# A transformer layer on one core: weights and x on one DMA queue, the last store on another, other numbers of buffers, another order

## What was changed

- Wk is issued by SyncE behind Wq and in front of the second tile of x, in place of ScalarE's queue, where it stood ahead of the biases.
- The last store (`OUT_BY_DVE = [3]`) is issued by ScalarE at the end of its list, in place of SyncE.
- `PROBS` is 4 in place of 3. The fourth buffer lies where the turned weights `w_t` did, so its first use waits for the last v.
- `F_AHEAD` is 2 in place of 4.
- The warm-up matmuls ahead of the second turned x stand ahead of the third turned weight.
- The planner's table `FAVOUR` is replaced as a whole, `PATIENCE` is 400, 200, 400 and 200 for GpSimd, ScalarE, SyncE and VectorE in place of 100, 50, 50 and 100, the arrivals of inputs are other figures, and one `turn_stack` is reckoned at 405 ns in place of 250. So the order of the steps on every engine is another.

```diff
 PATIENCE = {
-    'gpsimd': 100, 'scalar': 50, 'stay': 500, 'sync': 50, 'tensor': 100, 'vector': 100,
+    'gpsimd': 400, 'scalar': 200, 'stay': 500, 'sync': 400, 'tensor': 100, 'vector': 200,
 }
 FAVOUR = {
-    'max': (160500, 7500, 49437, 9630, 64000, 20000, 100500, -500),
+    'max': (99500, -300, 5000, -1000, 10000, 2000, 437, 20000),
...
-F_AHEAD = 4
-
-WARM_UP = {("turn_w", 0): 8, ("turn_w", 1): 2, ("turn_xn", 1): 4, ("qk", 0): 2}
+F_AHEAD = 2
+
+WARM_UP = {("turn_w", 0): 8, ("turn_w", 1): 2, ("turn_w", 2): 4, ("qk", 0): 2}
...
-PROBS = 3
+PROBS = 4
...
-    arrivals = {"x_in": [3250, 5700, 7000, 7000, 9900, 9900, 9900, 9900], "w_in": [5200, 6000, 8100, 13500],
-                "bias_in": [5000], "rope_in": [10500, 13000], "bo_in": [15000], "mask_in": [11000]}
+    arrivals = {"x_in": [3200, 6000, 7000, 7000, 9900, 9900, 9900, 9900], "w_in": [4850, 5700, 8000, 13500],
+                "bias_in": [4500], "rope_in": [11000, 13000], "bo_in": [15000], "mask_in": [10600]}
...
-            p.add(("turn_stack", n), "tensor", 250.0, [("low_dve" if t in LOW_BY_DVE else "low", t), at("turn_stack", n - 1), ("mask_copy", 0)], banks=1)
+            p.add(("turn_stack", n), "tensor", 405.0, [("low_dve" if t in LOW_BY_DVE else "low", t), at("turn_stack", n - 1), ("mask_copy", 0)], banks=1)
...
             p.add(("exp", v, m), "scalar", 75.0 + 1.645 * (C - q0),
-                  [("score", v, m), flat([e[::2] for e in exps], first_pv, n - PROBS, "pv")], frees=("score", v, m))
+                  [("score", v, m), flat([e[::2] for e in exps], first_pv, n - PROBS, "pv"),
+                   ("v", T - 1) if n == PROBS - 1 else None], frees=("score", v, m))
...
+        probs_last = sb("probs_last", [P, G, C])
+        probs_of = [probs[:, i, :, :] for i in range(PROBS - 1)] + [probs_last[:, :, :]]
...
+        def store(engine, n):
+            t = 2 * n
+            engine.dma_start(out[0, t * P:(t + 2) * P, :].rearrange("(t p) e -> p t e", p=P),
+                             out_sb[:, n % 2, :, :]).then_inc(stored[n], 16)
...
             load_x(0)
             load_w(0)
+            load_w(1)
             load_x(1)
             load_x(2)
             load_w(2)
...
-                elif kind == "store":
-                    t = 2 * n
-                    if n in OUT_BY_DVE:
-                        sp.wait_ge(out_ready_dve, OUT_BY_DVE.index(n) + 1)
-                    else:
-                        sp.wait_ge(out_ready, n + 1)
-                    sp.dma_start(out[0, t * P:(t + 2) * P, :].rearrange("(t p) e -> p t e", p=P),
-                                 out_sb[:, n % 2, :, :]).then_inc(stored[n], 16)
+                elif kind == "store" and n not in OUT_BY_DVE:
+                    sp.wait_ge(out_ready, n + 1)
+                    store(sp, n)
...
             act.dma_start(ident_sb[:, :], ident).then_inc(ident_in, 16)
-            act.dma_start(w_in[:, 1, :, :], Wk.rearrange("(b p) e -> p b e", p=P)).then_inc(qkv_w_in[1], 16)
             for i, b in enumerate((bq, bk, bv)):
...
+                    if k == PROBS - 1 and pair == 0:
+                        act.wait_ge(v_done, T)
+                    nc.scalar.activation(probs_of[k % PROBS][:, 2 * pair:2 * pair + 2, q0:C],
                                          ps[:, b0:b1 + 1:b1 - b0, q0:C], ACT.Exp, scale=SCALE).then_inc(exp_done, 1)
...
+            for i, n in enumerate(OUT_BY_DVE):
+                act.wait_ge(out_ready_dve, i + 1)
+                store(act, n)
```

More of the change, by code:

```diff
@@ L26 @@
 PATIENCE = {
-    'gpsimd': 100, 'scalar': 50, 'stay': 500, 'sync': 50, 'tensor': 100, 'vector': 100,
+    'gpsimd': 400, 'scalar': 200, 'stay': 500, 'sync': 400, 'tensor': 100, 'vector': 200,
 }
 FAVOUR = {
[L30 to L55, removed]
-    'max': (160500, 7500, 49437, 9630, 64000, 20000, 100500, -500),
-    'mean': (-80000, -100500, -80000, -80000, -80000, 0, 3000, 3000),
-    'mean2': (-3250, 20000, 20000, 80000, 3000, -300, 10000, 40000),
@@ L59 @@
[L59 to L97, removed]
[3 rows of a table removed]
@@ L101 @@
[L101 to L104, removed]
[4 rows of a table removed]
-    'xn_copy': (-2000, 300, 3000, 10000, 10000, 10000, 10000, -10000),
-    'xn_low': (-10250, -40000, 300, -202250, 80000, -2000, -300, -300),
+    'attn_copy': (-750, 1000, 1000, 300, 1000, 1000, 1000, 15500),
@@ new lines @@
+    'attn_low': (300, 300, 300, 300, -80000, 80000, -10000, 80000),
+    'bias_high': (1000, 40000, -1000, -1000, 0, -1000, -1000, -1000),
+    'bias_in': (80000, -10000, -10000, -10000, -10000, -10000, -10000, 3000),
+    'bias_low': (51125, 3000, 3000, 3000, 3000, 20000, 20000, 20000),
+    'bo': (80000, -10000, 10000, 1000, 9500, 40000, 10000, 20000), 'bo_in': (-5000, 40000, 0, 0, 0, 0, 0, 0),
+    'check': (260, 5000, -875, -300, 40000, -7200, -15500, -40000),
+    'down': (-80000, 10000, -40000, 5000, 3000, -20000, -1300, 40000),
@@ new lines @@
+    'eps': (300, -20000, -150, 39500, -10000, 0, 11125, -10000),
+    'eps2': (24500, 300, 80000, -1000, -9500, -1000, -125, -80000),
+    'exp': (-1000, 1000, 1000, 1000, 5000, -750, -41125, 3000),
+    'exponent': (40000, -3000, 100, 5000, 1000, 5000, -300, 0),
+    'fh': (-10000, -10000, -10000, -5500, 40000, 20000, -80000, 5000),
+    'fl': (8000, -10000, -10000, -10000, -9900, -10000, 80000, -3000),
+    'fl_dve': (-80000, 5000, 80000, 80000, 300, 80000, 80000, -300),
+    'fuse': (10000, 1000, -1000, 0, 10000, 80000, 3000, 3000),
@@ new lines @@
+    'gate': (-20000, 98875, -10000, 10000, 10000, 20000, 78500, 3000),
+    'gated': (10000, -5000, 1000, 1000, 1000, -10000, -3000, 500),
+    'high': (-23500, -100000, 0, -5000, -5000, -5000, -5000, -300),
+    'low': (80500, 1000, 1000, -20000, 39500, -20000, 40000, -20000),
+    'low_dve': (-750, -1000, -800, -80000, -1000, -1000, 5000, -1000),
+    'magic': (-161000, 32000, -5000, 10000, -5000, -20000, -18700, -12000),
+    'mask': (80000, 80000, -3000, -300, -5000, -51100, 1250, 1000),
+    'mask_copy': (39500, 300, 300, 300, 300, 300, -1000, 5000),
@@ new lines @@
+    'mask_in': (1000, -10000, 80000, 80000, 5000, 5000, 0, 80000),
+    'max': (99500, -300, 5000, -1000, 10000, 2000, 437, 20000),
+    'mean': (0, 1380, -80000, 1000, 1000, 1000, 10000, 3000),
+    'mean2': (1000, 2000, 16000, 5000, 9500, 3000, -500, 300),
+    'neg': (-80000, 1000, 2500, 1000, 1000, -3000, 5000, -10000),
+    'norm': (-20000, 0, -3000, 0, 5000, 300, -40000, -40500),
+    'o_copy': (-80000, 12500, -80000, 20000, -10000, 1300, 40000, 40000),
+    'out': (-100000, 0, -10000, -40000, -40000, -40000, 3000, 3000),
@@ new lines @@
+    'out_dve': (40000, -40000, -40000, -3000, -3000, -3000, -3000, -10000),
+    'power': (-80000, -80000, 10000, 10000, -300, 0, 0, -300),
+    'power2': (3000, 3000, -80000, 3000, -40000, 1000, 1100, 1000),
+    'project': (300, -40000, -1000, -1000, 50250, -1000, 10000, 5000),
+    'pv': (-300, 1000, 1000, -1000, 1000, 5750, 300, -16000),
+    'qk': (-1000, 10000, 5000, -1000, 39500, 5000, 20000, -20000),
+    'qk_copy': (-3000, -300, -3750, -950, -99500, 20000, 24500, -300),
+    'qk_low': (10000, 9500, 80000, 1000, -5000, 4250, 875, 0),
@@ new lines @@
+    'raw': (-5000, 20000, 20000, 10000, -5000, -5000, -5000, 5000),
+    'resid': (-80000, -40000, 50000, 300, 40000, -313625, 0, -300),
+    'rope': (-20000, -10000, -3000, 5000, 80000, 40000, 350, 3000),
+    'rope_cos': (10000, -300, 3000, 0, 20000, 80000, 16000, 20000),
+    'rope_in': (-10000, -10000, -10000, -10000, -10000, -10000, -10000, -3000),
+    'rope_sum': (20000, 20000, 20000, 40000, 20000, -10000, 4250, 3000),
+    'round': (-3500, -20000, -20000, -20000, -20000, -40000, -300, -5000),
@@ new lines @@
+    'rounded': (-10000, 1000, -40000, 300, 5000, 5000, -39500, 80000),
+    'rounding_begins': (40000, 40000, 300, 300, 300, -20000, -20000, -3000),
+    'scaled': (80000, -20000, -1000, 20000, 20000, 1000, 2900, 1000),
+    'score': (867, 1000, -375, 800, 0, 20000, 3000, 40000),
+    'set_mask': (20000, -3000, 6312, 12750, -2359, 520, 740, 0),
+    'shift': (-3000, -50000, -51500, 1000, -750, 300, -800, 300),
+    'shift_copy': (-5000, -20000, 20000, 0, -3000, 40000, 0, -300),
+    'shift_in': (3000, 300, 5000, -40000, -3000, 20500, 80000, 40500),
@@ new lines @@
+    'stack_act': (5000, 3000, -300, 0, -3000, -10000, -1000, 10000),
+    'stack_dve': (20000, 1000, -12750, -3000, 5000, 32500, 5000, 40000),
+    'stats': (-20000, 80000, -24500, 25625, -900, -99500, -10000, -10000),
+    'stats2': (-80000, -80000, 80000, -40000, 24500, -3000, 0, -10000),
+    'store': (16500, -80000, -40000, -10000, -20000, -3000, -300, 5000),
+    'taken': (5000, 0, 5750, 1000, 20000, 80000, 80000, 16000),
+    'tanh': (-750, -1000, -1000, -1000, 10000, -80000, -1000, 300),
@@ new lines @@
+    'turn_attn': (3440, -1000, -20000, 5000, 0, 4500, 0, 0),
+    'turn_o': (-3000, -20000, 3000, -1000, -300, -1000, 1000, 3000),
+    'turn_stack': (10000, -20750, -7500, -20000, 10000, -600, -3100, -7937),
```

(21 more changed lines are left out.)

## The program it belongs to

```python
# x: (1, 1024, 256) float32; H = 16 heads of D = 16
def attn(x):                                  # x after a layernorm
    q = rope((x @ Wq.T + bq).reshape(b, s, 16, 16))
    k = rope((x @ Wk.T + bk).reshape(b, s, 16, 16))
    v = (x @ Wv.T + bv).reshape(b, s, 16, 16)
    scores = einsum('bqhd,bkhd->bhqk', q, k) / sqrt(16)
    a = softmax(where(causal, -inf, scores))
    return einsum('bhqk,bkhd->bqhd', a, v).reshape(b, s, 256) @ Wo.T + bo
def ffn(x):                                   # x after a layernorm, weights rounded to float8 e4m3fn
    gate = silu((x @ f8(gate_w)) * gate_scale)        # 256 -> 768
    up = (x @ f8(up_w)) * up_scale
    return ((gate * up) @ f8(down_w)) * down_scale    # 768 -> 256
x = x + attn(layernorm(x))
x = x + ffn(layernorm(x))
```

## Baseline

| | |
|---|---|
| median of 3 runs | 225.78 us (224.64 to 226.06) |
| the profiled execution | 226.35 us, span 224.4 us, mean granted clock 0.963 |
| TensorE busy (matmuls) | 206.0 us, 92% |
| VectorE busy | 178.8 us, 80% |
| ScalarE busy | 141.6 us, 63% |
| GpSimd busy | 117.9 us, 53% |
| DMA | 6.51 MB |

### Its profile

One profiled execution on the slowest core, in us unless ns is written; L12 is line 12 of the kernel. 1 busy time (PEld: TensorE's weight loads), 2 busy tenths in 40 slices (PEclk: granted clock), 3 DMA queues, 4 the chain that ended last, 5 costly groups with the idle time before them and its releaser, 6 DMA issues.

```text
span 224.4 us, 4562 instructions
## 1 busy us (share of the span) xinstructions
PE 206.0 (92%) x1584; PEld 130.7 (58%) x1584; DVE 178.8 (80%) x315; ACT 141.6 (63%) x234; POOL 117.9 (53%) x144
## 2 busy tenths in 40 slices
PE   7498999998899799999998999999899999999991
PEld 3276888886556435354534436543433378898890
DVE  4399987699998978968999999999855146987754
ACT  2556787755586617557966986578779945444530
POOL 4039869516046715465537754653687333464712
PEclk9999999999999959679999999999999999999997
DMA  6920000000011000002011110000010000002002
GB/s 208 215 36 0 4 1 0 3 0 4 1 40 40 3 3 0 0 3 64 12 38 34 42 35 17 12 23 26 23 53 26 0 3 0 0 0 96 0 0 93
DMA packets 9824, 6.51 MB, mean 29 GB/s; under 512 B 4230, under 2 KB 9740, under 8 KB 9804
## 3 DMA queue, kind: packets, MB, share of 16 engines
q1 hardware_dynamic: 9376, 5.91, 9.6%
q10 hardware_dynamic: 428, 0.33, 0.4%
HBM read 5.06 MB, written 1.05 MB: 27 GB/s over the span
## 4 chain that ended last, share of the span: by engine, by line
PE 69%; DVE 17%; issue 5%; ACT 4%; DMA 2%; ACTq 1%; DVEq 0%
PE ps L1305 14%; DVE maxes L1055 10%; PE ps L1345 10%; PE ps L1288 9%; PE ps L1268 7%; PE ps L1238 5%; PE ps L1356 5%; PE ps L1210 3%; ACT probs L909 3%; PE ps L1252 3%; PE ps L1327 3%; PE ps L1225 2%; DMA probs<-in_L_attn_bv_dram 2%; PE ps L1311 2%; PE ps L1215 2%
## 5 line engine op out<-in xcount | busy, mean ns | idle before, releaser
L909 ACT ACTIVATE probs<-ps 128x1024 f32<-128x1024 f32 (+3 forms) x96 | 74.2, 813 | 29.9 <-PE ps L1288 29.0
L1055 DVE TENSOR_REDUCE maxes<-ps 128x2 f32<-128x1024 f32 (+2 forms) x80 | 85.3, 1108 | 9.1 <-PE ps L1268 8.7
L1305 PE MATMUL ps<-probs,v_ones 128*32 128x512 f32 (+3 forms) x384 | 43.3, 531 | 0.4 <-ACT probs L909 0.4
L1288 PE MATMUL ps<-q_stack,k_stack 50*128 50x512 f32 (+3 forms) x192 | 38.6, 412 | 2.6 <-DVE maxes L1055 1.2
L828 POOL TENSOR_SCALAR_AFFINE_SELECT probs<-probs 128x512 f32<-128x512 f32 x32 | 21.1, 659 | 35.4 <-ACT probs L909 35.4
L1268 PE MATMUL ps<-k_stack,q_stack 48*128 48x512 f32 (+3 forms) x192 | 37.6, 419 | 1.2 <-DVE maxes L1055 0.9
L1288 PEld LDWEIGHTS ps<-q_stack,k_stack 50*128 50x128 f32 x192 | 19.8, 192 | 30.2 <-ACT probs L909 15.4
L1268 PEld LDWEIGHTS ps<-k_stack,q_stack 48*128 48x128 f32 x192 | 18.6, 195 | 9.9 <-DVE maxes L1055 4.3
L1238 PE MATMUL ps<-ident_r,parts 128*128 128x128 f32 x128 | 19.2, 275 | 1.0 <-DVE parts L1020 0.9
L1238 PEld LDWEIGHTS ps<-ident_r,parts 128*128 128x128 f32 x128 | 17.2, 191 | 4.1 <-issue 2.5
L836 POOL TENSOR_TENSOR fl<-fuse,fh 128x512 fp32r<-128x512 f32 x10 | 13.0, 1305 | 12.4 <-ACT fh L946 12.4
(11 more groups left out here) (113 smaller groups left out, 379.3 us busy)
## 6 DMA issues: line engine op xcount, KB each, us to landing
out_dram<-out_sb SPq DMA_DIRECT2D x4, 256.0 KB, 2.2
w_work<-in_L_ffn_gate_w_dram SPq DMA_DIRECT2D x4, 192.0 KB, 2.4
w_work<-in_L_ffn_up_w_dram SPq DMA_DIRECT2D x4, 192.0 KB, 2.3
w_work<-in_L_ffn_down_w_dram SPq DMA_DIRECT2D x6, 128.0 KB, 2.0
x_sb<-in_L_attn_x_dram SPq DMA_DIRECT2D x1, 512.0 KB, 6.2
x_sb<-in_L_attn_x_dram SPq DMA_DIRECT2D x2, 128.0 KB, 3.0
w_in<-in_L_attn_Wq_dram SPq DMA_DIRECT2D x1, 256.0 KB, 3.5
w_in<-in_L_attn_Wk_dram ACTq DMA_DIRECT2D x1, 256.0 KB, 3.8
```

The lines of the kernel that those rows point to most:

```text
L909: nc.scalar.activation(probs[:, k % PROBS, 2 * pair:2 * pair + 2, q0:C], ps[:, b0:b1 + 1:b1 - b0, q0:C], ACT.Exp, scale=SCALE).then_inc(ex ...
L1055: nc.vector.reduce_max(maxes[:, u % 2, k0 // C, col:col + 2 * ni].rearrange("p (i b) -> p b i", b=2), ps[:, bank:bank + 2, 0:ni * w].rearr ...
L1288: last = nc.tensor.matmul(ps[:, bank[i], q0:C], half(k_stack, g, h, ROWS)[:, j * P:(j + 1) * P], half(q_stack, g, h, ROWS)[:, c * C + q0:( ...
L1305: last = nc.tensor.matmul(ps[32 * h:32 * h + 32, o, q0:C], v_ones[:, j, (g * G + h) * (D + 1):(g * G + h) * (D + 1) + 32], probs[:, k % PR ...
```

## Forecast, written ahead of the run

It saw no single limit: TensorE busy 206.0 of 224.4 us, VectorE nearly as full where maxima are taken. Terms -0.5, -0.3, +0.2, -0.3 and -1.0 summed to -1.9 us: 223.9 us, range 221.0 to 226.6.

## Timing with the edit

The edit cost 4.9% of the run time.

The kernel after takes 236.91 us (median of four: 235.0, 236.04, 237.77, 244.92) against 225.25 us before (224.64 to 226.06). The ratio is 1.049, 95% interval 1.039 to 1.058: slower by 4.9%; the ratio leaves out the execution of 244.92 us, which counts as a slow one.

A forecast was written before the change was run, and what follows sets the result against it.

The forecast's parts named there:

- The gain put on the new order: All engines' order, clock at 0.66 and 0.77 between 75 and 100 us: half of about 2 us counted, -1.0 us.
- the best case: An order without the TensorE gap ahead of the low clock between 75 and 100 us would win about 2 us.
- The way it could end slower: New order, rounding tiles two deep: one more TensorE gap and second clock fall, 227.5 us; slower by over 1%: 0.13.
- The start: First 12 us: taking Wk off ScalarE's queue moves the bias chain forward by its 0.47 us issue; -0.5 us.
- The end: Third and fourth store leave one queue back to back; an own queue saves the last at most one issue, -0.3 us.
- Two rounded tiles in place of four: Down-projections, 3.4 us in one piece at the end: two tiles bind only if TensorE comes to wait; +0.2 us.
- Four buffers of probabilities: They loosen ScalarE's lead over the products; no wait for such a buffer showed in the rows read; -0.3 us.

## Afterwards

### Why the prediction was wrong

The forecast was 223.9 us, in a range of 221.0 to 226.6; the kernel takes 236.91 us.

**The main cause.** The new order of the steps makes TensorE stand idle for 1.81 us from 50 us on, with further pauses up to 65 us that show once the one ahead is filled, and behind them its clock fell to half for 48 us in the profiled execution. The same 1,584 matmuls are busy for 223.1 us instead of 206.0, which is 17.1 of the 18.6 us more in the span. With matmuls that compute nothing new put into the places between 50 and 80 us, the fall there is gone and the kernel takes 229.46 us instead of 236.91, though it does more. With all of the change but the order of the steps, no long fall shows in the profile and the kernel takes 230.34 us. The kernel before, its order untouched, with one pause of 2.1 us put in at 50.6 us, takes 232 to 236 us in five of ten executions, with a mean clock of 0.923 to 0.944 in these. The idle time in all does not tell the kernels apart: from 50 to 80 us TensorE was idle for 3.27 us before, 2.17 after and 2.46 with the matmuls put in, and its longest pause there was 0.60, 1.81 and 0.66 us. The longer single pauses had the longer falls behind them (1.81 us and 47.8 us, 1.54 us and 23.9 us), but pauses of 0.73 and 0.51 us stand ahead of one of 10.2 us too. The best check needs no fit: at a mean clock of 0.921 the new order took 235.0 us, and at 0.923 the old order with the pause took 236.02. At the same clock the two orders cost about the same, to 1 us, though the second has the pause's own time in it; so nearly all of the 11.7 us between the medians is put down to the clock.

**What low clock costs.** Twice (1 - mean clock) times the span gives the time at half clock: 60.8 us and 36.8 us for the kernel after at 244.92 and 235.0 us, a slope of 9.92 / 24.0 = 0.41 us for each us at half. The kernel before with the long pause has 36.1 and 8.9 us at 236.02 and 225.3 us: 10.72 / 27.2 = 0.39. Lines through all four and all ten executions give 0.43 and 0.39; the executions of the other kernels, over smaller ranges, give 0.2 to 0.4, so these slopes are estimates. By 0.4 the two falls of the kernel before, 13.7 us in sum, cost some 5.5 us (an estimate), where the forecast said about 2 us. The Trainium skill, "TensorE: Matmul & The Clock Gate", section "HAM oscillation — how this bites in real kernels", reckons the penalty as the throttled time times one half, and says that waits between bursts of matmuls bring the clock down. The second these traces bear out, though the waits in the page's example are longer than the longest pauses ahead of the falls here, 0.5 to 2.9 us. Of the first they show 0.4, and the measurement decides. Why it is less was not tested; at full clock VectorE, busy for 14.97 of 15 us from 45 us on before, sets part of the pace.

**The gain put on the new order (forecast -1.0 us).** This is the step that failed. In the sum it took the falls of the clock at 78 to 98 us of the profile before as something that a new order could only take away or leave, and counted half of the best case; nothing in the diff spoke for fewer pauses. The runs showed the opposite: a fall of 47.8 us in the profiled execution, and nearly all of the 11.7 us lost by low clock. The new order moved VectorE's two steps of negated maxima, 1.57 us together, and a rotation of 1.54 us in front of the maximum that TensorE's next banks waited for, and TensorE stood for 1.81 us.

**The way it could end slower (forecast as the rival, 227.5 us).** Its mechanism was right: pauses from the new order, and a further fall of the clock. Its size was not: it took the next fall to last as long as the two known ones, 6.8 us each. The measured one lasted 47.8 us, and 23.9 and 10.2 us with one and two idle places filled. The chance of 0.13 for slower by over 1% was too small.

**The start (forecast -0.5 us).** Right in kind, too small. With the moved issues and the buffers but the old order, everything from the first projection on came 1.9 us sooner in one pair of traces. The first cast of the biases, on which it waits, began at 7.61 to 8.21 us in the three traces with Wk on ScalarE's queue and at 6.04 to 6.87 us in the five without, 1.5 us sooner in the mean. The forecast counted only Wk's issue of 0.47 us. But the biases' transfers, 2 KB each, had also stood behind Wk's 256 KB in ScalarE's queue: the piece of the chain from the last bias's issue to its use shrank from 4.78 us to 3.98 us in the kernel after. The forecast also called half of TensorE's 7.43 us of work in the first 12 us warm-up; it was 5.29 us, which changes nothing in the sum. The Trainium skill, "DMA: Bandwidth & Descriptors", section "Queues, rings and completion order", says that each DMA engine takes turns between the queues that have work. The trace agrees so far that the small loads came sooner once no large one stood in their queue. They still took 3.98 us beside the large loads of SyncE's queue.

**The end (forecast -0.3 us).** Nothing came of it. From the last matmul to the end it is 5.0 us in both traces. The forecast read the two issues of the last stores as back to back, 0.92 us for both; they are of 0.37 us each, and the second, at 221.56 us, had waited for VectorE's step, which ended at 221.54 us, and not for the queue.

**Two rounded tiles in place of four (forecast +0.2 us).** Mis-sized for the order that was there: with the old order kept, this part cost 5.7 us, with ScalarE waiting 9.6 us in all for down-projections. In the order made for two, TensorE's pauses there are 1.6 us in sum, against 0.13 before. The forecast read a block of 3.4 us of down-projections without a pause as slack; that it was work which four tiles had let pile up is an inference and was not tested.

**Four buffers of probabilities (forecast -0.3 us).** No gain shows: with the old order TensorE's lead over the kernel before went from 1.9 us to 1.7 us while they were in use. What they give by themselves in an order made for four no run shows.

**Still open.** Why a fall lasts 48 us in the new order and 3.4 us in the profiled execution of the old order with the long pause. TensorE was busy for 47.39 of the 47.8 us, so the pause that starts a fall does not set its length. The kernel before has a pause of 3.19 us at 8.2 us with no fall behind it, and the one after a pause of 2.92 us at 7.4 us with one. No run here tells these apart. Nor was the loss split between the new order's pauses: the fills up to 80 us left 229.46 us, with 76 matmuls of added work and two falls of 6.8 us, at 92.9 and 113.4 us, in it. And the new order was not run with the old queues and buffers.

### What to carry to other kernels

Compare TensorE's busy time for the same matmuls before anything else: if it grew, look at the granted clock, then at what TensorE did just ahead of each fall. A new order of steps on a full TensorE is a risk to its clock; look for places where its next banks wait for an engine that has other work first, and put other matmuls there. A kernel whose executions scatter by some per cent has to be judged by time against mean clock, since one profile shows one draw.

### What the hardware showed that was not expected

- A pause of TensorE at one place of the same program (2.07 us in the profiled execution) went with 225.3 us in one execution and 236.02 us in another, with mean clocks of 0.980 and 0.923.
- The clock stayed at half for 47.8 us while TensorE was busy for 39.59 of 40 us. Being busy by the profile did not bring it back.
- Adding 76 matmuls that change nothing made the kernel 7.45 us faster by the medians.
- The use of three bias loads of 2 KB began 1.5 us sooner in the mean (three traces against five) when one 256 KB load left their queue, though its issue took 0.47 us.
- From 50 to 80 us TensorE was idle for 3.27 us in pauses of at most 0.60 us at a clock of 1.00 up to 78.0 us, and behind a single pause of 1.81 us the clock fell within 0.6 us.
